# Heads layer of a graph network: order of ScalarE and TensorE work and the place of part of the masked scores changed

**Trace summary.** How to read it: one execution, slowest core, us unless ns; L and a number is a source line. 1 busy time by engine, 2 the same in 40 slices (tenths; PEclk the granted TensorE clock), 3 DMA queues, 4 the chain that set the end, 5 groups by cost and what they waited for, 6 DMA issues and landing times. The chain is left out here.

```text
span 8966.1 us, 118902 instructions
## 1 busy us (share of the span) xinstructions
PE 4905.1 (55%) x23526; PEld 4400.7 (49%) x23526; DVE 6694.4 (75%) x11997; ACT 4444.8 (50%) x11726; POOL 6506.7 (73%) x6675
## 2 busy tenths in 40 slices
PE   4777777777745555555554555555554444444444
PEld 4666666666634444444444444444444444444444
DVE  5777777777757777777776777777776777777777
ACT  4777777777634444444443444444443444444443
POOL 4777777777527777777776777777776777777776
PEclk8666666666665555555555555555555555555555
DMA  2222222222212222222211222222221222222221
GB/s 82 53 53 53 52 52 53 51 54 52 45 59 32 32 32 32 32 32 32 32 30 30 32 32 32 32 32 32 32 32 29 35 35 35 35 35 35 35 35 32
DMA packets 576413, 351.59 MB, mean 39 GB/s; under 512 B 451762, under 2 KB 452658, under 8 KB 576244
## 3 DMA queue, kind: packets, MB, share of 16 engines
q0 software_dynamic: 212992, 229.61, 16.0%
q1 hardware_dynamic: 362527, 118.16, 5.6%
q10 hardware_dynamic: 850, 3.37, 0.1%
HBM read 322.82 MB, written 27.76 MB: 39 GB/s over the span
## 5 line engine op out<-in xcount | busy, mean ns | idle before, releaser
L1600 POOL DMA_INDIRECT plain_rows_in<-table,plain_idx x4992 | 4734.1, 948 | 1525.3 <-issue 1523.2
L1848 PE MATMUL plain_ps_sums<-plain_rows_in,plain_prob 128*128 x10080 | 2297.6, 413 | 0.3 <-ACT plain_prob L1806 0.3
L1848 PEld LDWEIGHTS plain_ps_sums<-plain_rows_in,plain_prob 128*128 128x128 f32 x10080 | 2233.8, 330 | 26.4 <-ACT plain_prob L1806 0.9
L1027 POOL DMA_INDIRECT heads_rows_in<-h_in,heads_idx x1664 | 1758.8, 1057 | 629.2 <-issue 523.5
L1806 ACT ACTIVATE plain_prob<-plain_prob 128x2048 f32<-128x2048 f32 x312 | 595.8, 1910 | 1967.3 <-DVE plain_prob L1732 1967.3
L1870 PE MATMUL plain_ps_max<-ident,plain_column_max 128*128 128x128 f32 x312 | 148.2, 475 | 1816.1 <-DVE plain_column_max L1712 1816.1
L1797 ACT ACTIVATE plain_ps_score<-plain_mask,plain_rows_in 128x128 f32<-128x128 f32 x3744 | 1110.9, 350 | 0.0
L1870 PEld LDWEIGHTS plain_ps_max<-ident,plain_column_max 128*128 128x128 f32 x312 | 56.7, 182 | 1907.9 <-DVE plain_column_max L1712 1907.9
L1259 ACT ACTIVATE heads_masked<-heads_mask,heads_scores_sum 128x128 f32<-128x128 bf16 x3328 | 982.4, 388 | 0.3
L1732 DVE TENSOR_TENSOR plain_prob<-plain_prob,plain_ps_max 128x2048 f32<-128x2048 f32 x312 | 713.7, 2287 | 267.2 <-PE plain_ps_max L1875 267.2
L1654 DVE SCALAR_TENSOR_TENSOR plain_mask<-plain_mask,plain_ps_er 128x2048 f32<-128x2048 f32 x315 | 720.6, 2288 | 192.7 <-PE plain_ps_er L1823 192.5
(11 more groups left out here) (248 smaller groups left out, 8513.2 us busy)
## 6 DMA issues: line engine op xcount, KB each, us to landing
plain_rows_in<-table,plain_idx POOLq DMA_INDIRECT x4992
heads_edges<-in_edge_attr SPq DMA_DIRECT2D x108, 512.0 KB
heads_rows_in<-h_in,heads_idx POOLq DMA_INDIRECT x1664
plain_own<-table SPq DMA_DIRECT2D x324, 33.5 KB
table<-plain_out_sb SPq DMA_DIRECT2D x208, 33.5 KB
plain_idx<-in_src SPq DMA_DIRECT2D x324, 8.0 KB
plain_dst_ids<-in_dst SPq DMA_DIRECT2D x324, 8.0 KB
plain_unit_par<-unit_floats SPq DMA_DIRECT2D x324, 1.0 KB
```

Source lines behind the costliest of these rows:

```text
L1027: gp.indirect_dma_start(rows_in[h][:, t, :], None, table[:, :], bass.IndirectOffsetOnAxis(ap=idx[h][:, t:t + 1], axis=0)).then_inc(gathere ...
L1600: gp.indirect_dma_start(rows_in[h][:, t, :], None, table[:, :], bass.IndirectOffsetOnAxis(ap=idx[h][:, t:t + 1], axis=0)).then_inc(gathere ...
L1848: ins = te.matmul(sums[h % 2], prob[h % 2][:, t, :], rows, start=t == 0, stop=t == Q - 1)
```

**Timings so far.**

| quantity | us |
|---|---|
| median of 3 runs | 8957.8 (8955.66 to 8962.58) |
| the profiled execution | 8967.84 |
| its span | 8966.1 |
| POOL busy in the span | 6506.7 (73%) |
| DVE busy | 6694.4 (75%) |
| PE busy | 4905.1 (55%) |
| ACT busy | 4444.8 (50%) |

**Task.**

```python
h_edge = ((atom[src] + bond) @ W).reshape(-1, H, D)      # H = 2, D = 64
h_node = (atom @ W).reshape(-1, H, D)
el = einsum('ehd,hd->eh', h_edge, attn_l)
er = einsum('nhd,hd->nh', h_node, attn_r)
s = el + er[dst]
s = where(s > 0, s, 0.2 * s)
smax = segment_max(s, dst)
ex = exp(s - smax[dst])
alpha = ex / segment_sum(ex, dst)[dst]
ft = segment_sum(h_edge * alpha[..., None], dst)
h = ft.mean(axis=1)                                       # then batch norm and relu
```

**Patch.**

- The PSUM banks are set out anew: two banks for turning (three before), a bank for the pair scores alone; the results, projection and carried sums share a bank with the aggregation; the iota moves into the bank of the weights; the freed room holds two tiles (`ps_masked`) for the first 4 of each head's 16 masked score columns.
- ACT signals each head's masked scores in two halves, and DVE takes its maximum in two parts of 4 columns each, and reduces as before.
- ACT copies the turned pairs of unit n+1 between the masked scores of the two heads; the turned one-hot matrix is copied in two pieces, before and after the mask.
- PE turns the pairs of unit n+2 in turn n, ahead of the aggregation; it scores the pairs of n+1 between the two pieces of the one-hot transposes, and turns the result ahead of the expansion.
- The aggregation waits for the result copy of its turn, and the one-hot matrix for the weights of the turn before, as bank mates.

```diff
-    HALF = Q // 2
     PAIRS = Q // 2
-    TURN_BANKS = 3
-    SCORE_AT, PROJ_AT, CARRY_AT = BANK // 2, P, BANK - 2 * part
+    TURN_BANKS = 2
+    IN_PSUM = GROUP
+    HALVED = (Q - IN_PSUM) // 3
+    IOTA_AT = P
+    assert HALVED == IN_PSUM
+    RESULT_AT, PROJ_AT, CARRY_AT = heads * part, heads * part + NB, heads * part + NB + D
...
-        masked = sb("masked", [P, heads, Q, NB])
-        top = sb("top", [P, HALF, NB])
+        masked = sb("masked", [P, heads, Q - IN_PSUM, NB])
+        top = sb("top", [P, 2 * HALVED, NB])
...
-        ps_edge, ps_acc, ps_out, ps_weights, ps_iota = (
-            ps("ps_edge"), ps("ps_acc"), ps("ps_out"), ps("ps_weights"), ps("ps_iota"))
+        ps_edge, ps_acc, ps_scores, ps_weights = ps("ps_edge"), ps("ps_acc"), ps("ps_scores"), ps("ps_weights")
+        acc_ps, result_ps, proj_ps, carry_ps = (ps_acc[:, at:at + n] for at, n in (
+            (0, heads * part), (RESULT_AT, NB), (PROJ_AT, D), (CARRY_AT, heads * part)))
+        ps_masked = [ps(f"ps_masked{k}")[:, 0:IN_PSUM * NB].rearrange("p (t n) -> p t n", n=NB) for k in range(heads)]
         weights = ps_weights[:, 0:Q * heads].rearrange("p (t k) -> p t k", k=heads)
-        iota = ps_iota[:, 0:NB]
+        iota = ps_weights[:, IOTA_AT:IOTA_AT + NB]
...
                 def head_max(n, hd, step):
 
-                    ve.wait_ge(masked_made, heads * n + hd + 1)
-                    step(ve.tensor_tensor(top[:, :, :], masked[:, hd, 0:HALF, :], masked[:, hd, HALF:Q, :], ALU.max))
+                    ve.wait_ge(masked_made, 2 * heads * n + 2 * hd + 1)
+                    low, middle_part, high = (slice(k * HALVED, (k + 1) * HALVED) for k in range(3))
+                    step(ve.tensor_tensor(top[:, 0:HALVED, :], masked[:, hd, low, :], ps_masked[hd], ALU.max))
+                    ve.wait_ge(masked_made, 2 * heads * n + 2 * hd + 2)
+                    step(ve.tensor_tensor(top[:, HALVED:, :], masked[:, hd, middle_part, :], masked[:, hd, high, :],
+                                          ALU.max))
...
                         localize(i + (h == RING - 1), after(h))
+                        ve.wait_ge(weights_made, n + 1)
                         ve.wait_ge(aggregated, n + 1)
                         build_onehot(n + 1, after(h))
                         head_max(n, 0, step)
...
-                copy_onehot(0, 0)
+                def make_masked(n, hd):
+
+                    for t in range(Q):
+                        tile = ps_masked[hd][:, t, :] if t < IN_PSUM else masked[:, hd, t - IN_PSUM, :]
+                        ins = ac.activation(tile, mask[:, t, :], ACT.Identity, bias=scores_sum[:, t, hd:hd + 1])
+                        if t % (2 * IN_PSUM) == 2 * IN_PSUM - 1:
+                            ins.then_inc(masked_made, 1)
+
                 copy_pairs(0)
+                copy_onehot(0, 0, range(CHUNKS))
                 make_mask(0, 0)
...
                         ac.wait_ge(scores_ready, n + 1)
-                        for hd in range(heads):
-                            for t in range(Q):
-                                ins = ac.activation(masked[:, hd, t, :], mask[:, t, :], ACT.Identity,
-                                                    bias=scores_sum[:, t, hd:hd + 1])
-                            ins.then_inc(masked_made, 1)
-                        copy_onehot(n + 1, after(h))
+                        make_masked(n, 0)
                         copy_pairs(n + 1)
-                        ac.wait_ge(masked_made, heads * n + heads)
+                        make_masked(n, 1)
+                        copy_onehot(n + 1, after(h), range(0, TURN_BANKS))
+                        ac.wait_ge(masked_made, 2 * heads * n + 2 * heads)
                         make_mask(n + 1, after(h))
+                        copy_onehot(n + 1, after(h), range(TURN_BANKS, CHUNKS))
                         copy_scores(n + 1)
                         carry_sums(n, h)
                         copy_result(n)
...
                 def turn_pairs(n, k, h):
 
                     te.wait_ge(edges_loaded[h], 16 * k + 16)
-                    te.wait_ge(onehot_copied, CHUNKS * (n + 1))
+                    if not isinstance(n, int) or n > 0:
+                        te.wait_ge(onehot_copied, CHUNKS * n)
                     for j in range(PAIRS):
...
                 def score_pairs(n):
 
                     te.wait_ge(pairs_copied, n + 1)
-                    te.wait_ge(out_made, n)
+                    if not isinstance(n, int) or n > 0:
+                        te.wait_ge(scores_copied, n)
                     for j in range(PAIRS):
-                        at = SCORE_AT + 2 * heads * j
-                        ins = te.matmul(ps_out[:, at:at + 2 * heads], pairs_t[:, j, :], pair_w[:, :])
+                        at = 2 * heads * j
+                        ins = te.matmul(ps_scores[:, at:at + 2 * heads], pairs_t[:, j, :], pair_w[:, :])
                     ins.then_inc(scored, 1)
 
-                def turn_onehot(n, h):
+                def turn_onehot(n, h, chunks):
 
                     te.wait_ge(onehot_built, n + 1)
-                    for g in range(CHUNKS):
+                    te.wait_ge(pairs_copied, n + 1)
...
                 def turn_result(n, h):
 
+                    te.wait_ge(out_made, n + 1)
                     wait_apart(te, result_made, n + 1, passed_te)
-                    te.matmul(ps_out[0:NB, CARRY_AT:CARRY_AT + heads * part], shift_mat[before(h)][:, :], acc[:, :])
-                    te.transpose(ps_out[0:heads * D, 0:NB], result[:, :], con.ident[0:NB, 0:NB]
-                                 ).then_inc(result_turned, 1)
+                    te.matmul(carry_ps, shift_mat[before(h)][:, :], acc[:, :])
+                    te.transpose(result_ps, result[:, :], con.ident[0:NB, 0:NB]).then_inc(result_turned, 1)
 
                 def project(n):
 
                     te.wait_ge(result_copied, n + 1)
-                    te.matmul(ps_out[0:NB, PROJ_AT:PROJ_AT + D], result_t[:, :], w_heads[:, :]).then_inc(projected, 1)
-
-                def aggregate(h):
-
+                    te.matmul(proj_ps, result_t[:, :], w_heads[:, :]).then_inc(projected, 1)
+
+                def aggregate(n, h):
+
+                    te.wait_ge(out_made, n + 2)
+                    te.wait_ge(rows_weighted, n + 1)
                     for t in range(Q):
-                        ins = te.matmul(ps_acc[0:NB, 0:heads * part], onehot[h][:, t, :], weighted[:, t, :],
-                                        start=t == 0, stop=t == Q - 1)
+                        ins = te.matmul(acc_ps, onehot[h][:, t, :], weighted[:, t, :], start=t == 0, stop=t == Q - 1)
                     ins.then_inc(aggregated, 1)
...
                 te.wait_ge(w_made, 5)
-                turn_onehot(0, 0)
                 turn_pairs(0, 0, 0)
+                turn_onehot(0, 0, range(CHUNKS))
                 score_pairs(0)
+                turn_pairs(1, 0, 1)
                 with te.Fori(0, rounds) as i:
                     for h in range(RING):
                         n = te.snap(RING * i + h)
-                        te.wait_ge(pairs_copied, n + 1)
-                        turn_onehot(n + 1, after(h))
-                        turn_pairs(n + 1, i + (h == RING - 1), after(h))
+                        turn_onehot(n + 1, after(h), range(0, TURN_BANKS))
+                        score_pairs(n + 1)
+                        turn_onehot(n + 1, after(h), range(TURN_BANKS, CHUNKS))
                         te.wait_ge(columns_maxed, heads * n + heads)
                         for hd in range(heads):
                             ins = te.transpose(ps_edge[0:NB, MAX_AT + hd * P:MAX_AT + (hd + 1) * P],
                                                column_max[:, hd, :], con.ident[:, :])
                         ins.then_inc(maxima_turned, 1)
-                        score_pairs(n + 1)
+                        turn_result(n, h)
 
                         te.wait_ge(split_made, n + 1)
                         for t in range(Q):
                             te.matmul(ps_edge[:, PARTS * vals * t:PARTS * vals * (t + 1)],
-                                            onehot_t[h % 2][:, t * P:(t + 1) * P],
-                                            node_split[:, :, :].rearrange("p s k -> p (s k)"))
+                                      onehot_t[h % 2][:, t * P:(t + 1) * P],
+                                      node_split[:, :, :].rearrange("p s k -> p (s k)"))
                         te.matmul(carried_max, shift_mat[after(h)][:, :], node_vals[:, heads:vals]
                                   ).then_inc(expanded, 1)
-                        te.wait_ge(scores_copied, n + 2)
-                        turn_result(n, h)
                         project(n)
-                        te.wait_ge(rows_weighted, n + 1)
-                        aggregate(before(h))
+                        turn_pairs(n + 2, i + (h >= 2), before(h, 2))
+                        aggregate(n, before(h))
```

(34 more changed lines are left out.)

**Predicted.** The prediction took POOL's gathers, 21.9 us a unit, to bound the heads stage once compute fell to about 20.2 us; without 22.8 us of index waits the last unit starts 60 us earlier, giving 8900 us, range 8875 to 8940.

**Outcome.** The kernel now needs 2.1% less time.

The changed kernel takes 8767.53 us (median of 4 runs, 8765.0 to 8769.58) against 8960.19 us for the kernel before in the same measurement; the ratio is 0.9785, with a 95% interval of 0.9773 to 0.9797. It is faster by 193 us, about three times the 58 us that were forecast.

The account below looks back on a forecast made before the run.

Parts of the forecast that it names:

- The compute loop's new length: Heads stage, loop over DVE, ACT and PE: falls from about 22 us to about 20.2 us a unit.
- The forecast saving of 1.7 us: Heads stage, compute loop: 1.7 us less a unit, 104 * 1.7 = 177 us if all were collected.
- the cap by the gathers: POOL's gather loop in the heads stage, 21.9 us a unit: compute uses up its lead, then follows; 60 us gained.
- The terms of the compute loop: Heads stage: savings of 1.1, 0.78 and about 0.5 us; costs of some 0.2 and about 0.5 us a unit.
- taking the result copies from ahead of the masked scores: ACT in the heads stage: masked scores no longer start behind the result copies, saving about 1.1 us a unit.
- the 0.78 us before the expansion: DVE's wait for the expansion, which PE does behind the pair scores: the change takes away 0.78 us.
- the 0.5 us for the pair copies between the heads: ACT puts 1.1 us of pair copies between the heads, so the second head's maximum waits about 0.5 us again.
- 0.5 us less 0.2 us for its issues: DVE's divided maximum: about half a microsecond saved on the first maximum, some 0.2 us added by two issues.
- The slower rival: PE turns edges of two units ahead before aggregating; a late load stretches the loop to 22.5 us. Slower: 0.08.
- The price named for it: Whole kernel, should the late edge load stretch the loop to 22.5 us: about 8995 us.

**Why the prediction was wrong: the gathers were not a floor.**

**The main cause.** The kernel became 193 us faster because the edge pairs of the next unit left the path of each unit. Before, that path ran without slack from ScalarE's masked scores (9.45 us) over the one-hot copies, TensorE's pair transposes (1.97 us), the pair copies, the pair scores (3.57 us) and the expansion behind them to VectorE's logits, the copies of the result and the next masked scores, 22.3 us a unit; now a unit takes 20.5 us. Two kernels that differ only in the place of the pairs' work, with the one-hot transposes and copies set around it, show it: with the result turned late in both, 8977.58 us with the pairs in the old order and 8770.05 us in the new. With the result turned early in both it is 9018.75 against 8767.53 us, in separate measurements (ratios 1.0070 and 0.9785 to the kernel before). All four turn in two banks, where the kernel before had three. Which of the moves of the pairs (turned a unit ahead, copied between the heads, scored ahead of the maxima) gives how much was not tested. The new order with one undivided maximum in SBUF, as before, took 8824.33 us, that is 136 of the 193 us. The other 57 us come from dividing each head's maximum in two, which lets VectorE do half of it before the head is complete, and they exist only in the new order: the division alone, in the kernel before, took 8953.92 us at a ratio of 1.0000.

**The compute loop's new length, forecast at about 20.2 us a unit: nearly right.** It measured 20.48 us as a mean. The forecast saving of 1.7 us came out as 1.81 us, from 22.29 us and not from the 22 us that the prediction started at.

**The step that failed: the cap by the gathers.** The prediction took the gathers' own time in the old profile, (1758.8 + 523.5) / 104 = 21.9 us a unit, for the pace of an undisturbed GpSimd, let compute catch up with it, and placed the last gather at 2377. It came at 2216.08: the same gathers take 20.4 us a unit now, (1596.7 + 526.1) / 104. Compute did not catch up either. While the gathers were free to run ahead, from the third to the fifty-first unit, they took 20.17 us a unit and compute 20.49, so that their lead grew from 15 to 30 us, and it ended at 34; in the kernel before they took 21.8 us in units two to forty-one, compute 22.25. The gathers bounded neither kernel. The busy time of a gather held a wait. An undisturbed gather is 0.94 us, with 0.30 us to the next one, 16 of them 20 us a unit; the 1.9 us above that were stalls behind VectorE (shown below), and in the new order they come to 0.2 us a unit, with the maxima in PSUM or not (960 ns in the mean both times). The new order with undivided maxima lay between, with 988 ns. The wait was not bracketed as idle time, so the sum of busy and issue time looked like a floor. The signs stood in the old timeline: gathers of 0.95 and of 1.95 us in the same stream, and the plain layers, whose gathers took 948 ns against 1057 in the heads layer of the kernel before:

```profile
L1600 POOL DMA_INDIRECT plain_rows_in<-table,plain_idx x4992 | 4734.1, 948 | 1525.3 <-issue 1523.2
```

**The terms of the compute loop: nearly the right total, in part by the wrong moves.** The prediction gave 1.1 us to taking the result copies from ahead of the masked scores. They did cost that in the kernel before, where the logits were done at 1524.70 and the exponential began at 1525.85. But turning the result early did not earn it: with the result turned late again the changed kernel took 8770.05 us, 2.5 us more in all, since without the pairs the expansion comes 2.4 us before VectorE needs it and the copies have slack. In the old order turning it early gained nothing (a ratio of 1.0070 against 1.0016). The 1.1 us and the 0.78 us before the expansion were both parts of what moving the pairs gave; less the 0.5 us for the pair copies between the heads they make 1.4 us, and the new order with one maximum measured 136 / 104 = 1.3 us. For the divided maximum the prediction had 0.5 us less 0.2 us for its issues; it measured 57 / 104 = 0.55 us net. Adding up the waits of VectorE counted what each wait showed, and not which move would end it.

**The slower rival,** that TensorE would wait for the edges of two units ahead before it aggregates: it did not occur, and no instruction of TensorE waits for a load of edges between 150 and 2250 us. The transposes of those pairs run at 1529.96 right behind the projection, and the aggregation follows at 1531.67, 0.5 us after the rows are weighed. The price named for it was also off: from 22.29 us a unit, 22.5 us would be some 22 us more, about 8980 us and not 8995.

**PSUM.** The prediction gave no term to the place of the masked scores, and none is there: 8768.15 us with the tiles in SBUF, 8767.53 in PSUM.

**What to carry to other kernels.**

When two loops run side by side, the busy time of the one that seems the floor has to be looked at instruction by instruction: one operation with two durations (0.95 and 1.95 us) may hold a wait, and the shorter one times the count is the better estimate (here 20.0 us a unit, where the gathers ran free at 20.17). Follow the path of a unit through the engines from row to row until each starts where the last ends, and only then price a change; a wait that ends at a semaphore is worth its time only if nothing else is due behind it, and the same division of a maximum was worth 57 us in one order and nothing in the other. Work for a later unit that stands in order ahead of work for this one belongs where its engine would be idle.

**What the runs showed of the hardware that was not expected.**

GpSimd's indirect gathers stall behind VectorE instructions with both inputs in SBUF. The timeline of the kernel before, rows of DVE and POOL: a maximum with two SBUF inputs and the gather that starts in it, and then two weighing instructions with one input in PSUM and the gathers beside them.

```profile
1513.90 1.22 DVE L1099 TENSOR_TENSOR heads_top<-heads_masked 128x1024 f32<-128x1024 f32 x1
...
1513.98 1.95 POOL L1027 DMA_INDIRECT heads_rows_in<-h_in,heads_idx  x1 [0.31 <-issue]
...
1516.24 0.95 POOL L1027 DMA_INDIRECT heads_rows_in<-h_in,heads_idx  x1 [0.30 <-issue]
...
1520.09 2.35 DVE L1144 TENSOR_TENSOR heads_weighted<-heads_edges,heads_ps_weights 128x1024 f32<-128x1024 f32 x2
...
1519.99 0.95 POOL L1027 DMA_INDIRECT heads_rows_in<-h_in,heads_idx  x1 [0.30 <-issue]
...
1521.25 0.95 POOL L1027 DMA_INDIRECT heads_rows_in<-h_in,heads_idx  x1 [0.30 <-issue]
```

The gather that starts 0.08 us into the maximum takes 1.95 us and ends 0.81 us after it; the next is back at 0.95 us, and those beside the weighing keep 0.95 us. Between 400 and 2000 us of the kernel before, 161 of 1,158 gathers took over 1.05 us, and all gathers together 136 us more than 0.945 us each. Every one of the 161 starts inside a maximum (118) or the sum of edges and rows (43), the two long kinds with two SBUF inputs, and ends 0.81 to 0.83 us behind it. The same holds for all 664 gathers over 1.05 us in this stretch of the eight kernels here. The 152 gathers that start inside a maximum take 1.63 us in the mean, the 118 slow ones among them 1.82 us; of the other 34, 24 start in the last 0.04 us of the maximum and 10 in its first 0.04 us. Inside the equally long weighing, with an input in PSUM, they take 0.947 us (122), inside the reduce 0.946 us (143). The Trainium skill, page "SBUF — State Buffer", section "Who interferes with whom", states that a VectorE instruction with two SBUF inputs contends with a GpSimd instruction that reads SBUF; the trace agrees, with 1.63 us inside the maxima against 0.947 us inside the weighing.

How much is lost hangs on how much of the VectorE instruction is left when a gather starts in it. A slow gather ends 0.82 us behind that instruction and an undisturbed one takes 0.94 us, so a start in the last 0.12 us costs nothing. In the kernel before, gathers that start inside a maximum have 0.87 us of it left in the mean (152); in the new order with undivided maxima in SBUF 0.39 us (150); in the change with its tiles in SBUF 0.14 us (203). In the same stretch the second lost 53 us in 1,230 gathers, the third 18 us in 1,261, and the full change 17 us in 1,261. The 16 gathers of a unit take about 20 us, 16 * 1.25, and so do half the turns of the new compute loop; that the two engines therefore keep their phase from unit to unit, and that this is why so little is lost, was not tested by itself. Nor was it found what pace the gathers would keep if compute were faster than 20 us a unit.
